# Moving the loads of accumulator addresses in a graph-network kernel

## The chip, the cores and the metric

The kernel runs on one core of one Trainium2 chip. The metric is the device time of one execution in microseconds (us). The kernel before was run three times: 1228.27, 1228.71 and 1229.39, median 1228.71. All rows shown come from one more execution under the profiler. Engines are named as in the profile: PE (TensorE matmul), PEld (TensorE weight load), DVE (VectorE), ACT (ScalarE), POOL (GpSimd), SP (SyncE). A q behind the name (DVEq) is that engine's sequencer, the part that computes addresses, waits for semaphores and hands work to the engine.

## The reference, cut to what matters

There are 3125 nodes with 32 features and 53125 edges, sorted by their target node. Three rounds pass messages along the edges and sum them at the target node:

```
h = relu(layernorm(x))
w = relu(edge_attr_32 @ W1 + b1) @ W2 + b2                     # per edge, 4 x 8 x 8 weights
message = products of h[src], w and the edge's 4 numbers in edge_attr_4
x = x + segment_sum(message, dst) + h @ si                      # stage 1
h = relu(layernorm(x))
a = segment_sum(h[src], dst) / degree                           # stage 2
h1 = relu(a @ W1_l + b1 + h @ W1_r)
y = h1 @ W2_l
x = x + segment_sum(y[src], dst) / degree + b2 + h1 @ W2_r      # stage 3
```

## The kernel before, in words

The edges are cut into 425 tiles of 125, five tiles a group, 85 groups. Because edges are sorted by target, the targets of one group lie in a narrow window of nodes. PE multiplies the messages with a one-hot matrix and leaves a small window of sums in PSUM; DVE adds it to `acc`, a [96, 3173] accumulator in SBUF, at a column that depends on the data. That column has to be brought from SBUF into a register of DVE's sequencer first (`value_load`, or `values_load_multi_w_load_instructions` for several; both appear as TENSOR_LOAD). Behind each load stand, for each address, a register operation and a range check (ISA in the order, FUSED_REGOPS and SEQ_ASSERT in the profile).

Stage 1 (the loop `over_groups`, with `messages` as DVE's part) does one group per step. DVE's queue runs in the order in which it is written: `sum_factor_d` (tile z_d), `add_window` of the group two back (L1030 loads the address, L1035 adds), `times_sh1` (L1086, L1090) of the group one back, `products` (L1062, L1065, L1068), the one-hots of edges `edge_hots` (L1103, L1105), `sum_products` (the reduction L1079), more one-hots. The steps of eight groups at the start, and of those from 68 on, are written out; between them stands a loop whose body is four groups. The edges' one-hots are counted into a compact `adjacency` for the first 75 groups; the last ten groups have none. PE's order in a step is: counts, hidden layer (L772), weights (L786, L788), and last the window of the group one back (L814), which waits for `msg_ready` and for `added`, the add of the window before, since both share one PSUM place. The last tile of weights (L786, L788 again) waits for DVE's products.

Stages 2 and 3 apply the kept adjacency: 15 units of five groups. ACT and DVE widen the adjacency from bytes to bf16 (`widen`; DVE's share is L1168), PE multiplies `parts` (h split into three bf16 parts) with it (`apply`, L858), and DVE adds 15 windows per unit into `acc` (`add_windows`, L1175 loads three addresses at a time, L1185 adds). Each add waits for the one before it by a semaphore. The last ten groups, which have no adjacency, are a batch in two halves of 15 adds each. `over_units` writes out units 0 to 2, loops over units 3 to 11 in a body of three, runs the batch, and writes out units 12 to 14. So there are 17 blocks of 15 adds in each of the two stages, 34 in all (510 adds).

DVE's order in a unit is: widen the next unit, wait for the unit's product (`applied`), then five times: load three addresses, three adds.

Of the kernel before, what the change touches and what calls it, by code (L numbers as in the profile page):

```python
# [92 lines left out]
def gnn(nc, x_in, src_in, dst_tiles_in, dst_groups_in, ef_t_in, sh_in, w1_in, b1_in, w2_in, si0_in, si1_in,  # L93
        sage1_in, sage1_b_in, sage2_in, sage2_b_in, const_in, columns_in, out):
    ctx = ExitStack()
    with ctx:
# [426 lines left out]
        def _(act):  # L523
# [151 lines left out]
            for ph in (1, 2):  # L675
# [31 lines left out]
                over_units(act, unit, lambda copy_next=copy_next: over_batches(act, n_pass, copy_next), BEFORE + 1)  # L707
# [16 lines left out]
        def _(pe):  # L724
# [40 lines left out]
            for ph in range(3):  # L765
# [81 lines left out]
                else:  # L847
                    def apply(u, c, again, ph=ph):
# [34 lines left out]
                    pe.wait_ge(parts_ready[ph - 1], 1)  # L883
                    over_units(pe, apply, lambda sum_batch=sum_batch: over_batches(pe, n_pass, sum_batch))
# [20 lines left out]
        def _(dve):  # L905
# [205 lines left out]
            def messages(group):  # L1111
# [3 lines left out]
                if group(-2) is not None:  # L1115
                    add_window(group(-2))
# [4 lines left out]
                sum_products(group(0))  # L1121
                edge_hots(group(0), 1)
# [4 lines left out]
            for ph in range(3):  # L1127
                if ph == 0:
# [13 lines left out]
                    for k in range(BLOCKS // TURNED):  # L1142
                        a, z = k * TURNED, (k + 1) * TURNED
                        dve.wait_ge(sums_turned[0], k + 1)
                        got = psum[:TILE, k, 0:TURNED * ROWS].rearrange("p (b r) -> p b r", r=ROWS)
                        scalars = x[:, a:z, 0:MUL]
# [5 lines left out]
                        vec.tensor_scalar(degree[:, a:z], got[:, :, DEG], 1.0, None, ALU.max)  # L1152
                    layernorm_relu(1, xc, sq)
                    vec.reciprocal(inv[:, :], degree[:, :]).then_inc(inv_ready, 1)
                else:
                    top, mid, lowest = (parts[:, :, k * FEAT:(k + 1) * FEAT] for k in range(PARTS))
                    vec.memset(parts[:, :, ROWS:128], 0.0)
                    dve.wait_ge(h_ready[1] if ph == 1 else y_ready, 1)
                    done(vec.tensor_copy(top, h[:, :, :]))
                    done(vec.tensor_tensor(xc[:, :, :], h[:, :, :], top, ALU.subtract))  # L1160
                    done(vec.tensor_copy(mid, xc[:, :, :]))
                    vec.tensor_tensor(lowest, xc[:, :, :], mid, ALU.subtract).then_inc(parts_ready[ph - 1], 1)
# [8 lines left out]
                    def add_windows(windows, rows, row, g0, sem_of, before, after=None, ph=ph):  # L1171


                        for g in range(UNIT):
                            _, at = nc.values_load_multi_w_load_instructions(  # L1175
                                row[0:1, bass.ds((g0 + g) * NQ, NQ)], engines=(mybir.EngineType.DVE,), min_val=0,
                                max_val=NODES)
                            for q, (tiles, off, w) in enumerate(QS):
                                m = g * NQ + q
                                if after is not None and m == 0:  # L1180
                                    dve.wait_ge(*after)
                                elif before is not None or m:
                                    dve.wait_ge(sem_of[ph - 1], (0 if before is None else before) + m)
                                to = acc[0:rows, bass.ds(at[q], w)]
                                vec.tensor_tensor(to, to, windows[0:rows, g, off:off + w], ALU.add  # L1185
                                                  ).then_inc(sem_of[ph - 1], 1)
# [129 lines left out]
```

## Time and profile before

| | us |
|---|---|
| median of 3 runs | 1228.71 |
| profiled execution, whole | 1229.46 |
| its span, first to last instruction | 1227.2 |
| DVE busy | 798.3 (65%) |
| PE busy | 683.4 (56%) |
| ACT busy | 553.9 (45%) |
| POOL busy | 517.2 (42%) |
| chain that ended last: DVE, DVEq, issue | 42%, 26%, 24% |

The busy share is a mean over three stages that have little in common. The view of stretches splits it; the chain says which engine's sequence ended last, and its part "DVEq" is time in which DVE's sequencer, not its lanes, was at work. "issue" is time in which an engine waited for nothing that the profile shows.

### The profile page before, as it was taken

To read this page: it belongs to the slowest core of one execution; us is meant where nothing else is said; L and a number is where in the kernel's file an instruction comes from. 1 tells how busy PE (TensorE), PEld (TensorE's weight loads), DVE (VectorE), ACT (ScalarE), POOL (GpSimd) and SP (SyncE) were. 2 spreads that over 40 slices of the span, in tenths; PEclk is the share of its full clock that TensorE was granted. 3 is DMA by queue.
4 is the path that set the end of the run, shared out by engine and by line. 5 is a ranking of instruction groups with operands and counts; after the bars stand their busy time and mean duration, and the time that the engine had idled before them with its cause. 6 is when DMAs were issued, how large, how long until landed. Compare 5 with 4: busy or idle time off the path is not lost.

```text
span 1227.2 us, 19579 instructions
## 1 busy us (share of the span) xinstructions
PE 683.4 (56%) x3836; PEld 423.9 (35%) x3837; DVE 798.3 (65%) x2217; ACT 553.9 (45%) x1486; POOL 517.2 (42%) x565
## 2 busy tenths in 40 slices
PE   2676777777777777777768443432314733231322
PEld 1533444444444444444435432221312622121311
DVE  6299999999999999999998843223223433222133
ACT  3266666666666666666665253342113533332200
POOL 3376666666666666666776057200000375000000
PEclk9589888888888888888887666665566666665665
DMA  2111111111111111111111020000000000000000
GB/s 91 21 24 23 22 21 21 21 21 21 21 21 21 21 21 21 21 21 21 23 26 21 1 63 13 5 0 1 1 1 0 17 14 11 1 1 0 1 1 13
DMA packets 27953, 21.21 MB, mean 17 GB/s; under 512 B 12490, under 2 KB 26965, under 8 KB 27800
## 3 DMA queue, kind: packets, MB, share of 16 engines
q0 software_dynamic: 16800, 8.64, 4.6%
q1 hardware_dynamic: 9724, 10.17, 3.4%
q10 hardware_dynamic: 1372, 1.82, 0.5%
q14 instruction: 42, 0.34, 0.1%
q8 instruction: 15, 0.25, 0.1%
HBM read 18.96 MB, written 1.61 MB: 17 GB/s over the span
## 4 chain that ended last, share of the span: by engine, by line
DVE 42%; DVEq 26%; issue 24%; PE 6%; DMA 1%; SPq 0%; ACT 0%; ACTq 0%
DVEq L1175 18%; DVE prod L1068 7%; DVE acc L1185 7%; DVE column_hot L1105 6%; DVE row_hot L1103 4%; DVE prod L1065 3%; DVE msg L1079 3%; DVEq L1185 2%; DVE prod L1062 2%; DVEq L1030 2%; DVE dprod L1042 1%; DVE msg L1090 1%; DVE z_d L1048 1%; PE psum L858 1%; PE psum L895 1%
## 5 line engine op out<-in xcount | busy, mean ns | idle before, releaser
L490 POOL DMA_INDIRECT gath<-table,src_slot x425 | 411.5, 968 | 254.5 <-ACT src_slot L561 124.9
L1185 DVE TENSOR_TENSOR acc<-acc,psum 96x20 f32 (+3 forms) x510 | 85.9, 168 | 322.1 <-issue 264.9
L858 PE MATMUL psum<-piece,parts 125*128 125x260 bf16 x750 | 142.3, 374 | 251.8 <-DVE piece L1168 230.5
L681 ACT CAST piece<-adjacency 128x1300 bf16 (+1 forms) x120 | 144.3, 1271 | 227.5 <-PE psum L858 227.5
L630 ACT CAST adjacency<-psum 128x500 f32 (+3 forms) x225 | 116.9, 519 | 201.8 <-PE psum L801 199.4
L858 PEld LDWEIGHTS psum<-piece,parts 125*128 125x128 bf16 x750 | 96.3, 132 | 296.7 <-DVE piece L1168 237.9
L1079 DVE TENSOR_REDUCE msg<-prod 125x240 f32<-125x1920 f32 x85 | 182.1, 2143 | 1.0
L788 PE MATMUL psum<-w,hid 64*125 64x256 f32 x850 | 171.2, 429 | 0.0
L801 PE MATMUL psum<-column_hot,row_hot 125*128 125x500 bf16 (+1 forms) x375 | 137.4, 438 | 44.1 <-DVE column_hot L1105 42.9
L786 PE MATMUL psum<-bias_rows,bias_ones 64*125 64x256 bf16 x425 | 88.3, 344 | 112.9 <-DVE prod L1068 112.9
L1105 DVE TENSOR_SCALAR column_hot<-columns,key 125x500 bf16<-125x500 int16 (+1 forms) x375 | 128.3, 342 | 0.0
L515 POOL DMA_INDIRECT batch_rows<-table,batch_src x100 | 94.4, 944 | 61.5 <-DVEq L1192 31.6
L620 ACT ACTIVATE z_v<-gath,sh_all 125x24 f32<-125x24 f32 x425 | 112.9, 308 | 2.0 <-DVE prod L1068 2.0
L786 PEld LDWEIGHTS psum<-bias_rows,bias_ones 64*125 64x125 bf16 x425 | 39.8, 153 | 201.3 <-DVE prod L1068 144.4
L592 ACT ACTIVATE distance<-const,dst_rel 125x48 f32<-125x48 f32 x425 | 104.0, 322 | 0.0
L814 PEld LDWEIGHTS psum<-hot,msg 125*96 125x96 f32 x850 | 99.7, 193 | 8.5 <-DVE msg L1090 5.2
L814 PE MATMUL psum<-hot,msg 125*96 125x48 f32 x850 | 99.5, 272 | 4.9 <-DVE msg L1090 4.9
L1068 DVE TENSOR_TENSOR prod<-psum,z_v 125x960 f32<-125x960 f32 x85 | 97.3, 1145 | 0.0
L772 PE MATMUL psum<-ef,w 128*128 128x375 f32 x170 | 95.0, 650 | 1.4 <-ACT hid L587 1.4
L1103 DVE TENSOR_SCALAR row_hot<-columns,src_p 125x128 bf16<-125x128 int16 x375 | 95.3, 254 | 0.0
L788 PEld LDWEIGHTS psum<-w,hid 64*125 64x125 f32 x850 | 91.9, 226 | 9.5 <-issue 4.8
L506 POOL MEMSET acc<- 96x3173 f32 x2 | 5.5, 2740 | 182.4 <-PE psum L891 176.3
(139 smaller groups left out, 644.6 us busy)
## 6 DMA issues: line engine op xcount, KB each, us to landing
gath<-table,src_slot POOLq DMA_INDIRECT x425, 2.4
ef<-in_ef_t_dram SPq DMA_DIRECT2D x85, 46.9 KB
ef<-in_ef_t_dram SPq DMA_DIRECT2D x85, 31.2 KB
batch_rows<-table,batch_src POOLq DMA_INDIRECT x100, 2.4
table<-h ACTq DMA_DIRECT2D x3, 390.6 KB
inv_deg<-inv_row SPq DMA_DIRECT2D x1, 1171.9 KB, 7.4
sh_all<-in_sh_dram SPq DMA_DIRECT2D x1, 830.1 KB
x<-in_x_dram SPq DMA_DIRECT2D x1, 390.6 KB
```

Of the source, the lines that this page charges most:

```text
L490: pool.indirect_dma_start(out=gath[r][:, t, :], out_offset=None, in_=tables[0], in_offset=bass.IndirectOffsetOnAxis(ap=src_slot[r][:, t:t ...
L681: nc.scalar.copy(piece[p][:, :, :], adjacency[:, bass.ds(u * UNIT, UNIT), p * PIECE * CW: (p + 1) * PIECE * CW]).then_inc(act_pieces[ph - ...
L788: last = nc.tensor.matmul(weights_ps[s][:, t, :], hid[s][half:half + HID0, at * TILE:(at + 1) * TILE], w2[half:half + HID0, :], start=Fals ...
L801: last = nc.tensor.matmul(counts_ps[:, 0:BLOCKS * w], row_hot[s][:, t, :], column_hot[s][:, t, 0:BLOCKS * w], start=(t == tiles[0]), stop= ...
L814: last = nc.tensor.matmul(window_ps, msg[s][:, t, :], hot[r][:, t, :], start=(t == 0), stop=(t == GROUP - 1))
L858: last = nc.tensor.matmul(applied_ps[c], parts[:, p * PIECE + b, :], piece[p][0:TILE, :, b * CW:(b + 1) * CW], start=(p == 0 and b == 0), ...
L1068: vec.tensor_tensor(prod[:, :, 3:6, :, :].rearrange("p t m o i -> p t (m o i)"), w[:, :, 128:192].rearrange("p t (m n) -> p t m n", m=1).t ...
L1079: vec.tensor_reduce(msg[s][:, :, 0:SUMS].rearrange("p t (c o) -> p t c o", c=PATHS), prod[:, :, :, :, :], AX_X, ALU.add).then_inc(products ...
L1103: vec.tensor_scalar(row_hot[s][:, t, :], columns[:TILE, 0:128], src_p[:, bass.ds(i * GROUP + t, 1)], None, ALU.is_equal)
L1105: last = vec.tensor_scalar(column_hot[s][:, t, 0:BLOCKS * w], columns[:TILE, 0:BLOCKS * w], key_of[:, bass.ds(i * GROUP + t, 1)], None, AL ...
L1175: _, at = nc.values_load_multi_w_load_instructions(row[0:1, bass.ds((g0 + g) * NQ, NQ)], engines=(mybir.EngineType.DVE,), min_val=0, max_v ...
L1185: vec.tensor_tensor(to, to, windows[0:rows, g, off:off + w], ALU.add).then_inc(sem_of[ph - 1], 1)
```

## The change

In stage 1 the load of the address is a function of its own (`place`), and `add_window` with its load stands behind `sum_products` instead of behind `sum_factor_d`. In stages 2 and 3 one load brings all 15 addresses of a unit (`places`), ahead of the wait for `applied`, and the 15 adds follow in one chain. Around the batch, PE applies unit 12 before the batch, ACT widens unit 13 before it, and DVE widens unit 13 at its start. The split of h into `parts` is done in five pieces, and PE waits for each piece. A memset and a reciprocal stand ahead of the second layernorm.

```
-                over_units(act, unit, lambda copy_next=copy_next: over_batches(act, n_pass, copy_next), BEFORE + 1)
+                over_units(act, unit, lambda copy_next=copy_next: over_batches(act, n_pass, copy_next), BEFORE + 2)
...
                         for p in range(PIECES):
+                            if not again and c == 0:
+                                pe.wait_ge(parts_ready[ph - 1], p + 1)
...
-                    pe.wait_ge(parts_ready[ph - 1], 1)
-                    over_units(pe, apply, lambda sum_batch=sum_batch: over_batches(pe, n_pass, sum_batch))
+                    over_units(pe, apply, lambda sum_batch=sum_batch: over_batches(pe, n_pass, sum_batch), BEFORE + 1)
...
-            def add_window(group, behind=False):
+            def place(group):
+
+                return dve.value_load(base_row[0:1, bass.ds(group.i, 1)], min_val=0, max_val=NODES)
+
+            def add_window(group, at, behind=False):
...
-                at = dve.value_load(base_row[0:1, bass.ds(i, 1)], min_val=0, max_val=NODES)
                 dve.wait_ge(summed, n + 1)
...
                 sum_factor_d(group(0))
-                if group(-2) is not None:
-                    add_window(group(-2))
                 if group(-1) is not None:
                     times_sh1(group(-1))
                 products(group(0))
                 edge_hots(group(0), 0)
                 sum_products(group(0))
+                if group(-2) is not None:
+                    add_window(group(-2), place(group(-2)))
                 edge_hots(group(0), 1)
...
                     def end(group, j):
-                        add_window(group(-2))
                         times_sh1(group(-1))
-                        add_window(group(-1), behind=True)
+                        add_window(group(-2), place(group(-2)))
+                        add_window(group(-1), place(group(-1)), behind=True)
...
+                    for p in range(PIECES):
+                        a, z = p * PIECE, (p + 1) * PIECE
+                        done(vec.tensor_copy(top[:, a:z, :], h[:, a:z, :]))
+                        done(vec.tensor_tensor(xc[:, a:z, :], h[:, a:z, :], top[:, a:z, :], ALU.subtract))
+                        done(vec.tensor_copy(mid[:, a:z, :], xc[:, a:z, :]))
+                        vec.tensor_tensor(lowest[:, a:z, :], xc[:, a:z, :], mid[:, a:z, :], ALU.subtract
+                                          ).then_inc(parts_ready[ph - 1], 1)
...
+                    def places(row, g0):
+
+                        _, at = nc.values_load_multi_w_load_instructions(
+                            row[0:1, bass.ds(g0 * NQ, ADDS)], engines=(mybir.EngineType.DVE,), min_val=0,
+                            max_val=NODES)
+                        return at
+
+                    def add_windows(windows, rows, at, sem_of, before, ph=ph):
+
+
+                        for m in range(ADDS):
+                            g, (tiles, off, w) = m // NQ, QS[m % NQ]
...
-                        if not (known and u == UNITS - 1):
+                        if not (known and u in (BEFORE, UNITS - 1)):
                             widen(u + 1, True)
+                        at = places(q_row0, u * UNIT)
                         dve.wait_ge(applied[ph - 1], u * PIECES + PIECES)
...
+                            at = places(q_row, v * BATCH + k * UNIT)
                             dve.wait_ge(batch_summed[ph - 1], nb * HALVES + k)
...
+                    def middle(batch=batch, move=move, widen=widen):
+
+                        widen(BEFORE + 1, True)
+                        over_batches(dve, n_pass, batch, move)
```

First place: DVE's queue in the loop of stage 1, one group. acc is the accumulator, psum in L1035 the window; msg are messages, prod the products, z_d a small factor. Before:

```order
L1048 TENSOR_REDUCE z_d<-dprod 125x40 [waits d_read]
L1030 TENSOR_LOAD base_row
L1030 ISA x2
L1035 ISA [waits summed]
L1035 TENSOR_TENSOR acc<-acc,psum 96x48
L1086 TENSOR_TENSOR msg<-msg,sh_all 125x5x24 [waits products_summed]
L1090 TENSOR_TENSOR msg<-msg,sh_all 125x5x8
L1062 TENSOR_TENSOR prod<-psum,gath 125x5x128 [waits weights_ready,factors_ready,d_ready]
```

After, the same queue from the reduction L1083 (it was L1079) on:

```order
L1083 TENSOR_REDUCE msg<-prod 125x5x48 [waits weights_read,summed]
L1030 TENSOR_LOAD base_row
L1030 ISA x2
L1039 ISA [waits summed]
L1039 TENSOR_TENSOR acc<-acc,psum 96x48
L1107 TENSOR_SCALAR row_hot<-columns,src_p 125x128
```

The load, its checks and the add moved from between z_d and the two multiplications of msg to the place behind the long reduction; z_d is now followed by the multiplications at once.

Second place: DVE's queue in the loop of stage 2, the start of a unit; piece is the widened adjacency, q_row the row of addresses. Before, with the first three of its adds:

```order
L1168 ISA [waits applied1]
L1168 COPY piece<-adjacency 128x1300
L1205 REGISTER_ALU
L1175 ISA [waits applied1]
L1175 TENSOR_LOAD q_row
L1175 ISA x6
L1183 REGISTER_ALU
L1185 ISA [waits sums_added1]
L1185 TENSOR_TENSOR acc<-acc,psum 96x20
```

After:

```order
L1177 ISA [waits applied1]
L1177 COPY piece<-adjacency 128x1300
L1182 ISA
L1182 TENSOR_LOAD q_row
L1182 ISA x30
L1218 REGISTER_ALU
L1193 REGISTER_ALU [waits applied1]
L1197 ISA [waits sums_added1]
L1197 TENSOR_TENSOR acc<-acc,psum 96x20
```

One load with 30 register operations and checks stands where five loads with six each stood between the adds, and the wait for the unit's product (applied1) moved from ahead of the load to behind it.

Third place: PE's queue at the end of stage 1, whose order is unchanged; it shows what the window of sums waits for. The wait `added` is signalled by DVE's add (L1035 before, L1039 now).

```order
L786 MATMUL psum<-bias_rows,bias_ones 125x256 [waits weights_read]
L788 MATMUL psum<-w,hid 125x256
L814 MATMUL psum<-hot,msg 96x48 [waits added,hot_ready,msg_ready]
L814 MATMUL psum<-hot,msg 96x48 x4
L778 REGISTER_ALU
L786 MATMUL psum<-bias_rows,bias_ones 125x256 [waits weights_read,hid_ready]
```

Nothing moved on PE here; what moved is the instruction on DVE that ends the wait of L814.

## Rows read from the trace of the kernel before

**Rows 1.** Stretches: us; busy us (count) of PE, PEld, DVE, ACT, POOL; clock, DMA, GB/s.

```profile
57.00:691.00 634.00, 471.94 (x2654) 270.13 (x2652) 603.22 (x1513) 384.95 (x1315) 399.04 (x413) 0.84 0.12 21
717.80:943.40 225.60, 72.45 (x460) 50.76 (x457) 64.50 (x275) 68.31 (x60) 43.56 (x47) 0.62 0.03 4
977.50:1213.20 235.70, 69.24 (x434) 47.99 (x432) 64.46 (x275) 62.50 (x53) 43.74 (x47) 0.61 0.02 4
```

**Rows 2.** Waits of DVE: what waited for what, us in total, times, longest.

```profile
DVE acc L1185 <- issue: 264.9, 166, 5.1
DVE acc L1035 <- issue: 25.6, 81, 0.5
```

**Rows 3.** Timeline of DVE in stage 1: start, us, instruction, idle before it.

```profile
304.99 2.14 DVE L1079 TENSOR_REDUCE msg<-prod 125x240 f32<-125x1920 f32 x1
307.05 0.24 DVE L1103 TENSOR_SCALAR row_hot<-columns,src_p 125x128 bf16<-125x128 int16 x1
...
308.45 0.28 DVE L1048 TENSOR_REDUCE z_d<-dprod 125x40 f32<-125x120 f32 x1
309.05 0.20 DVE L1035 TENSOR_TENSOR acc<-acc,psum 96x48 f32 x1 [0.31 <-issue]
309.20 0.28 DVE L1086 TENSOR_TENSOR msg<-msg,sh_all 125x120 f32<-125x120 f32 x1
```

**Rows 4.** Timeline of PE in the same group.

```profile
304.28 0.32 PE L786 MATMUL psum<-bias_rows,bias_ones 64*125 64x256 bf16 x1 [2.12 <-DVE prod L1068]
...
305.11 0.97 PE L814 MATMUL psum<-hot,msg 125*96 125x48 f32 x10
```

**Rows 5.** Stretches of about one group each in stage 1, columns as in rows 1.

```profile
291.00:298.60 7.60, 7.60 (x40) 4.61 (x40) 7.30 (x20) 4.79 (x16) 4.74 (x5) 0.66 0.12 21
298.60:306.40 7.80, 4.65 (x34) 2.66 (x33) 7.39 (x20) 4.68 (x16) 4.80 (x5) 1.00 0.12 21
```

**Rows 6.** The address loads: ns min/median/max, first and last start.

```profile
L1030 DVEq TENSOR_LOAD <-base_row x85: 300/306/318, 71.4 to 688.6; - x85
...
L1175 DVEq TENSOR_LOAD <-q_row x170: 739/745/766, 716.1 to 1210.7; - x170
```

**Rows 7.** Timeline of DVE in stage 2, columns as in rows 3.

```profile
746.74 0.78 DVE L1185 TENSOR_TENSOR acc<-acc,psum 96x20 f32 x3 [1.61 <-issue]
...
752.09 0.17 DVE L1185 TENSOR_TENSOR acc<-acc,psum 96x12 f32 x1
...
759.86 0.78 DVE L1185 TENSOR_TENSOR acc<-acc,psum 96x20 f32 x3 [1.78 <-issue]
...
871.17 0.78 DVE L1185 TENSOR_TENSOR acc<-acc,psum 96x20 f32 x3 [1.77 <-issue]
```

**Rows 8.** Timeline of DVE in stage 3, in and around its loop.

```profile
1011.11 0.78 DVE L1185 TENSOR_TENSOR acc<-acc,psum 96x20 f32 x3 [1.59 <-issue]
...
1055.32 1.51 DVE L1168 CAST piece<-adjacency 128x1300 bf16 x1 [3.01 <-issue]
1059.43 0.78 DVE L1185 TENSOR_TENSOR acc<-acc,psum 96x20 f32 x3 [2.60 <-PE psum L858]
...
1141.55 0.78 DVE L1185 TENSOR_TENSOR acc<-acc,psum 96x20 f32 x3 [2.13 <-issue]
```

**Rows 9.** DMA queues between 1051 and 1060 us: packets, MB, share.

```profile
q14 instruction: 4, 0.03, 1.3%
```

**Rows 10.** Timeline of DVE in the batch of stage 2.

```profile
881.10 0.74 DVE L1185 TENSOR_TENSOR acc<-acc,psum 32x20 f32 x3 [5.06 <-issue]
...
904.57 0.75 DVE L1185 TENSOR_TENSOR acc<-acc,psum 32x20 f32 x3 [1.78 <-issue]
```

**Rows 11.** Groups of DVE instructions by shape: busy us, mean ns, idle before.

```profile
L1160 DVE TENSOR_TENSOR xc<-h,parts 125x800 f32<-125x800 f32 x2 | 2.0, 992 | 0.1
...
L1276 DVE TENSOR_TENSOR h<-h,inv 125x160 f32<-125x160 f32 x5 | 1.6, 324 | 0.2
```

**Rows 12.** Timeline of PE at the end of stage 1.

```profile
689.01 1.83 PE L814 MATMUL psum<-hot,msg 125*96 125x48 f32 x10 [3.05 <-DVE msg L1090]
```

More of the change, by code:

```diff
@@ L1151, in _ @@
                                                    .rearrange("p b (m o) -> p b m o", m=3), ALU.add))
-                        vec.tensor_scalar(degree[:, a:z], got[:, :, DEG], 1.0, None, ALU.max)
+                    vec.memset(parts[:, :, ROWS:128], 0.0)
+                    vec.reciprocal(inv[:, :], degree[:, :]).then_inc(inv_ready, 1)
                     layernorm_relu(1, xc, sq)
-                    vec.reciprocal(inv[:, :], degree[:, :]).then_inc(inv_ready, 1)
+                    dve.wait_ge(h_ready[1], 1)
                 else:
                     top, mid, lowest = (parts[:, :, k * FEAT:(k + 1) * FEAT] for k in range(PARTS))
[L1157 to L1162, printed above, removed]
+                    if ph == 2:
+                        dve.wait_ge(y_ready, 1)
+                    for p in range(PIECES):
[5 more added lines that the diff above has]
+                                          ).then_inc(parts_ready[ph - 1], 1)
                     def widen(u, again, ph=ph):
@@ L1169, in widen @@
                                                                       3 * PIECE * CW]).then_inc(dve_pieces[ph - 1], 1)
[L1171 to L1186, printed above, removed]
+                    def places(row, g0):
[6 more added lines that the diff above has]
+                            g, (tiles, off, w) = m // NQ, QS[m % NQ]
+                            if before is not None:
+                                dve.wait_ge(sem_of[ph - 1], before + m)
+                            elif m:
+                                dve.wait_ge(sem_of[ph - 1], m)
+                            to = acc[0:rows, bass.ds(at[m], w)]
+                            vec.tensor_tensor(to, to, windows[0:rows, g, off:off + w], ALU.add
+                                              ).then_inc(sem_of[ph - 1], 1)
                     dve.wait_ge(counts_kept, n_pass * (KEPT * NQ))
@@ L1198, in _, with unit, batch @@
                     batch_adds = dve.snap(n_pass * (BATCHES * HALVES * ADDS))
[L1200 removed]
+                    def unit(u, c, again, ph=ph, widen=widen, add_windows=add_windows, places=places):
                         known = isinstance(u, int)
[L1203 removed]
+                        if not (known and u in (BEFORE, UNITS - 1)):
                             widen(u + 1, True)
+                        at = places(q_row0, u * UNIT)
                         dve.wait_ge(applied[ph - 1], u * PIECES + PIECES)
                         if known and u == BEFORE:
[L1207 to L1208 removed]
+                            dve.wait_ge(batch_sums[ph - 1], batch_adds)
+                            add_windows(applied_ps[c], ROWS, at, late_added, None)
                         elif known and u > BEFORE:
[L1210 removed]
+                            add_windows(applied_ps[c], ROWS, at, late_added, (u - BEFORE) * ADDS)
                         elif known and u == 0:
[L1212 removed]
+                            add_windows(applied_ps[c], ROWS, at, sums_added, None)
                         else:
[L1214 to L1216 removed]
+                            add_windows(applied_ps[c], ROWS, at, sums_added, u * ADDS)
+                    def batch(v, nb, ph=ph, add_windows=add_windows, places=places):
                         dve.wait_ge(batch_free[ph - 1], nb)
@@ L1228, in batch @@
                             before = dve.snap(nb * (HALVES * ADDS) + ((BATCHES - 2) * HALVES + k) * ADDS)
+                            at = places(q_row, v * BATCH + k * UNIT)
                             dve.wait_ge(batch_summed[ph - 1], nb * HALVES + k)
[L1230 removed]
+                            add_windows(batch_ps[k], FEAT, at, batch_sums, before)
                             dve.wait_ge(batch_sums[ph - 1], before + ADDS)
@@ L1245, in move @@
                         dve.wait_ge(moved[ph - 1], j * 5 + 5)
-                    over_units(dve, unit, lambda batch=batch, move=move: over_batches(dve, n_pass, batch, move))
+                    def middle(batch=batch, move=move, widen=widen):
+                        widen(BEFORE + 1, True)
+                        over_batches(dve, n_pass, batch, move)
+                    over_units(dve, unit, middle)
                     dve.wait_ge(late_added[ph - 1], (UNITS - BEFORE) * ADDS)
```

9 lines of the change are left out of this document (1 added, 8 removed).

## The prediction

> **What bounds the kernel now.** I read the stretches first [rows 1]. In stage 1 (634 us, 85 groups, 7.46 us each) DVE is busy 603 of 634 us and PE 472: DVE is the bound, and only what shortens DVE's sequence counts. In the adds of stages 2 and 3 (226 and 236 us) no engine is busy a third of the time, so something that is not an engine's work sets the pace. The waits of DVE say what [rows 2]: 264.9 us before the adds L1185 and 25.6 us before the add L1035 are "issue", DVE idle with nothing to wait for but its own sequencer. The source view of the loads [rows 6] puts a TENSOR_LOAD right there. So stages 2 and 3 are bound by DVE's sequencer, one instruction behind the other.
>
> **Stage 1: the load goes behind the reduction.** Now the load stands behind z_d, a reduction of 0.28 us; z_d ends at 308.73, the add starts at 309.05, 0.31 us idle [rows 3]. In the new place the load (0.31) and its checks run while the reduction of 2.14 us runs, so their cover is some four times as long as the idle time they cause now; without cover they would cost what they cost now. 81 such stretches are 25.6 us [rows 2]. Back-to-back instructions also overlap by 0.08 us (the reduction would end at 307.13, the next starts at 307.05 [rows 3]); where DVE idles, that is lost, and it comes back 84 times, 6.7 us. The add itself only changes place. At the end of the stage the last two windows on PE follow each other where one ran early before: one window more in the chain, 1.83 us [rows 12]. Sum -25.6 - 6.7 + 1.8 = -30.5.
>
> What becomes late: PE's window waits for the add before it. It started at 305.11, 0.9 us after the products [rows 4]; now it waits until the reduction is through (307.05) and the add too, 307.3, so 2.2 us later. Queued behind it are the counts of the next group, the hidden layer and the weights that DVE's next but one products need. A full-clock group has 4.65 us of PE work [rows 5], the new period is about 7.1, so PE still waits at the end of each step rather than DVE; ACT's factors and POOL's gathers hang on the counts too, both busy under two thirds [rows 1]. I take 0 for this.
>
> **Stages 2 and 3: the price of a block of 15 adds.** Loading one address takes 306 ns, three 745 [rows 6]: 220 ns for each more, so 15 take 306 + 14 x 220 = 3.38 us. Nothing before shows a load of 15. Its bounds are the load of three (0.745, if more came free) and five of them (3.73); I take the line through both rows, since two points that rise by the number of addresses are nearer to it than to either end. Over 34 blocks the ends are 34 x 2.64 = 90 us less and 34 x 0.35 = 12 us more.
> The Trainium skill, "Runtime: NRT & Kernel Launch", section "Instruction fetch mechanics", puts such a register load at about 200 ns a register even in bulk; by it 15 would take 3.0 us, and the sum would be 13 us lower. The measured 220 decides.
> The 30 checks are not saved. Three adds take 0.78 us and the idle stretch before them 1.61 [rows 7]; less the load of 0.745 that leaves 0.288 for each address, and 15 x 0.288 = 4.32 stays. The adds are a chain by semaphore, 0.305 from start to start (0.78 is two steps and 0.17), so 15 take 4.44 us.
> - Written-out units: before 5 x (0.78 + 1.61) = 11.95, after 3.38 + 4.32 + 4.44 = 12.14. Slightly dearer, since four adds that stood behind a load now wait for the chain. Four such units in each stage: +1.6. Units 0 and 12 come out even: unit 12 loses a widening ahead of its load, and in unit 0 the split of h takes longer. That split's 4 instructions of about 0.99 become 20 of about 0.32 [rows 11], 2.4 us more, which the new load, no longer waiting for PE's product, pays back.
> - Looped units: an idle stretch is 1.78 [rows 7], 0.17 more for register arithmetic in each of five groups; after, it is paid about twice. 12.14 + 0.4 = 12.54 each, 112.9 for nine. Before, stage 2's loop ran from 752.26 to 871.95 = 119.7 [rows 7]: -6.8. Stage 3's ran from 1011.89 to 1142.33 = 130.4 [rows 8]: -17.5.
> - Why stage 3's loop is 10.7 us longer on the same code: at its jump back DVE idled 3.01 us before the widening and 2.60 before the add (1055.32 and 1059.43 [rows 8]), and just then 4 packets of instructions were fetched [rows 9]. 0.03 MB in 4 packets is 8 KB each. The body before has 269 instructions, and the gap between the stalls, three instructions behind the loop's head, says that a packet ends there; so the body touched one packet too many to stay resident, in this loop only. I counted the new positions: the body has 245 instructions, and in both stages its ends keep 20 and more instructions from the next such edge. I take both jumps of stage 3 as free; it is 10 of the 17.5.
> - The batch: from the loop's end at 871.95 to its last add at 905.32 is 33.4 us [rows 7, 10]. After: the load starts when the one-hot compare is handed over, about 876.0 (881.10 - 5.06 [rows 10]) or up to 1 us earlier, and beside PE's sums instead of behind them; 8.1 + 4.4 twice ends at about 901. -4.3 to -5.1; I take -4.7, twice, -9.4.
> PE's earlier unit 12, ACT's earlier widening and the moved memset and reciprocal lie beside DVE's chain or change places in it: 0.
>
> **Sum.** -30.5 + 1.6 - 6.8 - 17.5 - 9.4 = -62.6. From the profiled execution's 1229.46 that is 1166.9; the median of the runs lies 0.75 lower, so 1166 us.
>
> **Rivals.**
> 1. PE comes late in stage 1 in its slow stretches. At clock 0.66 PE was busy 7.60 of 7.60 us [rows 5], more than the new period, and the window now starts 2.2 us later. For: a slow group ends PE's step behind DVE's. Against: the next group at full clock (4.65) makes it up, and the stage's mean is 472 of 634 busy [rows 1], 5.6 a group. If DVE waited 1 us in every tenth group and half of the ten short last groups gained nothing, 10 us are lost: 1176.
> 2. The instruction fetch stays, in one loop or the other: 10 us of the 17.5 are not gained, 1176. For: positions are counted, not seen. Against: the margin of 20 instructions.
> 3. The load cannot start under the reduction. Then the add idles there as it did here, and stage 1 gains nothing: 1197. Against: idle before the add is 0.31 [rows 3], less than load and checks, so part of them runs under z_d today.
> 4. Addresses beyond the third come cheaper: half way to the lower end, 1121.
> 5. Slower: TensorE's clock falls to its low level (1.2 GHz) through stage 1. The place is the window that waits; the price is PE's work at 0.5, 2 x 4.65 = 9.3 us a group against 7.46, 75 x 1.84 = 138 us, less the 32 gained later: about 1335. It beats the gain only when a group takes 0.4 us longer than now (32 / 85), that is when about four fifths of the stage run at the low level; now the mean is 0.84 [rows 1], a third. For: in 298.60 to 306.40 PE ran at 1.00, idled 2.12 before 304.28 [rows 4], and all its waiting of a step now falls into one gap. Against: that gap, about 2.3 us at full clock, is no longer than the one it has now.
> The Trainium skill, "TensorE: Matmul & The Clock Gate", section "What's actually happening", says that the low level is the default and recent activity releases the high one; by that rule gathering PE's idle time in one place is what could bring the drop, and the time would be that of this rival. The trace agrees so far: 0.62 and 0.61 in the two stages in which PE idles most [rows 1].
>
> **Chances.** Forecast 0.66 (its own range 1157 to 1174), rival 1 0.11, 2 0.07, 3 0.04, 4 0.05, 5 0.04, and 0.03 for others. The range from 1150 to 1183 takes in the forecast, rivals 1 and 2 and part of the unknown price of the load (0.2 us either way per block is 7). About 0.2% (2.5 us) can be told from no change. Faster: all but rival 5 and a little, 0.94; the same 0.01; slower 0.05.
>
> **What would show it.** In stage 1 the idle time before the add gone and z_d followed by the multiplications within 0.2 us, the group near 7.1 us; no DVE wait on the weights. The load of 15 at 3.4 us, blocks of 12.1 and 12.5 us, no fetch of instructions in either loop, both loops 113 us. It is wrong if the load of 15 is off the line, if DVE waits for PE's weights, or if 5-us gaps stand at a jump back.

## The result, and the profile after

The changed kernel takes 1140.03 us (median of four; 1138.95 to 1144.15) against 1228.71 before: 0.928 of the time, with an interval of 0.926 to 0.931. A fourth run of the kernel before took 1301.11 us, a slow one, and is left out of the 1228.71 and of the ratio. The forecast was 1166 with a range from 1150 to 1183: the sign was right, and the time lies 10 us below the range. The profiled execution took 1140.49 us, its span is 1138.3.

The stretches answer to [rows 1]; the columns are those of that group.

```profile
57.00:653.30 596.30, 455.46 (x2654) 268.50 (x2653) 588.78 (x1513) 371.41 (x1315) 432.57 (x413) 0.87 0.13 23
683.50:884.80 201.30, 74.02 (x451) 51.29 (x449) 64.51 (x275) 66.27 (x58) 42.49 (x46) 0.65 0.03 4
922.90:1124.20 201.30, 72.69 (x425) 49.68 (x423) 64.51 (x275) 60.29 (x51) 42.52 (x46) 0.62 0.03 4
```

Stage 1 is 38 us shorter with the same number of DVE instructions: DVE is idle 7.5 us in it, where it was idle 31. The adds of the two later stages took 225.6 and 235.7 us; they now take 201 each, with DVE's busy time unchanged, so the gain is all idle time. The waits of DVE (what waited for what, us in total, times, longest) answer to [rows 2]:

```profile
DVE acc L1197 <- issue: 152.3, 23, 8.1
DVE acc L1197 <- PE psum L860: 59.5, 11, 6.6
...
DVE prod L1066 <- PE psum L788: 6.4, 3, 4.8
DVE acc L1039 <- PE psum L814: 3.8, 2, 2.1
```

In stage 1 "issue" before the adds is gone from the list. What is left there is 3.8 us of waiting for the last windows of PE and 6.4 for its weights. In the later stages the idle time before the adds (212 us in 34 stretches) is still the bulk; where PE is named in it, it had mostly been done long before, as the experiments show. The timeline of DVE for one step of stage 1 (start, us, instruction) answers to [rows 3]:

```profile
303.48 0.33 DVE L1109 TENSOR_SCALAR column_hot<-columns,key 125x500 bf16<-125x500 int16 x1
303.74 2.13 DVE L1083 TENSOR_REDUCE msg<-prod 125x240 f32<-125x1920 f32 x1
305.81 0.18 DVE L1039 TENSOR_TENSOR acc<-acc,psum 96x48 f32 x1
305.92 0.24 DVE L1107 TENSOR_SCALAR row_hot<-columns,src_p 125x128 bf16<-125x128 int16 x1
...
307.45 0.28 DVE L1052 TENSOR_REDUCE z_d<-dprod 125x40 f32<-125x120 f32 x1
307.65 0.27 DVE L1090 TENSOR_TENSOR msg<-msg,sh_all 125x120 f32<-125x120 f32 x1
```

The add starts 0.06 us before the reduction's recorded end, with no idle time, and from the start of z_d to the start of the multiplication it is 0.20 us instead of 0.75 (the add stood between them). The source view of the load in this step shows where it ran:

```profile
L1030 DVEq TENSOR_LOAD <-base_row x1: 309/309/309, 303.2 to 303.2; - x1
L1030 DVEq SEQ_ASSERT  x1: 23/23/23, 303.8 to 303.8; - x1
```

It is written behind the reduction, but it began at 303.2 and was over before the reduction began at 303.74: the sequencer was ahead of the lanes and ran it while they still had one-hots to do. So it is in 72 of the 85 groups, with a lead of 0.54 to 0.70 us; in most of the last ten steps, which have no one-hots in front of the reduction, the load starts 0.02 us after it.

The surprise stands in the source view of the loads (ns min/median/max, first and last start). First all 34 loads of 15 addresses, then two of them, those of unit 4 and of unit 5 in stage 2:

```profile
L1182 DVEq TENSOR_LOAD <-q_row x34: 1540/3385/3404, 677.7 to 1112.0; - x34
...
L1182 DVEq TENSOR_LOAD <-q_row x1: 1568/1568/1568, 725.4 to 725.4; - x1
...
L1182 DVEq TENSOR_LOAD <-q_row x1: 3382/3382/3382, 736.3 to 736.3; - x1
```

The median, 3.385 us, is the forecast's 3.38. But the same instruction also takes 1.54 to 1.57. It does so ten times: in units 0, 4, 8 and 12 of each stage and in the first half of each batch. The timeline of DVE at units 3, 4 and 5 shows what that is worth:

```profile
720.87 4.38 DVE L1197 TENSOR_TENSOR acc<-acc,psum 96x20 f32 x15 [6.87 <-issue]
725.33 1.51 DVE L1177 CAST piece<-adjacency 128x1300 bf16 x1
731.46 1.38 DVE L1197 TENSOR_TENSOR acc<-acc,psum 96x20 f32 x5 [4.63 <-PE psum L860]
...
744.12 4.38 DVE L1197 TENSOR_TENSOR acc<-acc,psum 96x20 f32 x15 [6.45 <-PE psum L860]
```

From unit 3's adds to unit 4's it is 10.6 us, from unit 4's to unit 5's 12.7; the idle stretch ahead of unit 4 is 1.8 us shorter than the one behind it and 2.2 shorter than the one before.

Where the 89 us came from, by the starts of the last add of each part in the two profiled executions (the end after the last add and units 1 and 2 together changed by under 0.7 us; the half of the forecast's +1.6 that falls to units 1 and 2 is left out with them):

| part | before | after | forecast | measured |
|---|---|---|---|---|
| stage 1 to its last window | 690.98 | 653.25 | -30.5 | -37.7 |
| to unit 0's last add, stages 2, 3 | 36.95, 44.32 | 34.52, 42.50 | 0 | -4.3 |
| loop of stage 2 (units 3 to 11) | 119.70 | 109.92 | -6.8 | -9.8 |
| loop of stage 3 | 130.44 | 110.15 | -17.5 | -20.3 |
| the two batches | 33.39, 32.91 | 26.24, 26.12 | -9.4 | -13.9 |
| units 12 to 14, stages 2, 3 | 38.08, 37.98 | 36.33, 36.15 | +0.8 | -3.6 |

### The profile page after: what moved, and what is told of

It is laid out like the page before. It is cut to its first block, busy times and chain, and to the rows that moved or that the text cites. A ratio compares the mean times of both kernels' runs of the same rounds, so it can differ in the third digit from the quotient of the medians.

```text
span 1138.3 us, 19409 instructions
## 1 busy us (share of the span) xinstructions
PE 677.1 (59%) x3836; PEld 426.7 (37%) x3837; DVE 786.8 (69%) x2248; ACT 540.2 (47%) x1486; POOL 550.7 (48%) x565
## 4 chain that ended last, share of the span: by engine, by line
DVE 43%; issue 24%; DVEq 23%; PE 8%; DMA 1%; SPq 0%; ACT 0%; ACTq 0%
DVEq L1182 15%; DVE acc L1197 8%; DVE prod L1072 8%; DVE column_hot L1109 6%; DVE row_hot L1107 4%; DVE prod L1069 3%; DVEq L1197 2%; DVE prod L1066 2%; PE psum L860 2%; DVEq L1030 2%; DVE dprod L1046 1%; DVE acc L1039 1%; DVEq L1107 1%; DVE msg L1090 1%; DVE msg L1083 1%
## 5 line engine op out<-in xcount | busy, mean ns | idle before, releaser
L490 POOL DMA_INDIRECT gath<-table,src_slot x425 | 445.0, 1047 | 185.4 <-issue 113.5
L860 PE MATMUL psum<-piece,parts 125*128 125x260 bf16 x750 | 151.8, 391 | 217.9 <-DVE piece L1177 203.8
L860 PEld LDWEIGHTS psum<-piece,parts 125*128 125x128 bf16 x750 | 100.3, 137 | 268.4 <-DVE piece L1177 203.7
L1083 DVE TENSOR_REDUCE msg<-prod 125x240 f32<-125x1920 f32 x85 | 181.7, 2137 | 1.0
L814 PE MATMUL psum<-hot,msg 125*96 125x48 f32 x850 | 100.3, 271 | 125.8 <-DVE acc L1039 123.9
L788 PE MATMUL psum<-w,hid 64*125 64x256 f32 x850 | 164.5, 421 | 0.0
L814 PEld LDWEIGHTS psum<-hot,msg 125*96 125x96 f32 x850 | 91.7, 186 | 142.0 <-issue 113.4
L801 PE MATMUL psum<-column_hot,row_hot 125*128 125x500 bf16 (+1 forms) x375 | 130.2, 417 | 12.6 <-ACT adjacency L630 8.8
L1109 DVE TENSOR_SCALAR column_hot<-columns,key 125x500 bf16<-125x500 int16 (+1 forms) x375 | 123.8, 330 | 0.0
L788 PEld LDWEIGHTS psum<-w,hid 64*125 64x125 f32 x850 | 89.3, 218 | 12.7 <-issue 5.2
L772 PE MATMUL psum<-ef,w 128*128 128x375 f32 x170 | 89.7, 617 | 1.4 <-ACT hid L587 1.4
L786 PE MATMUL psum<-bias_rows,bias_ones 64*125 64x256 bf16 x425 | 84.6, 330 | 2.2 <-DVE prod L1072 2.1
L1066 DVE TENSOR_TENSOR prod<-psum,gath 125x640 f32<-125x640 f32 x85 | 68.8, 810 | 6.4 <-PE psum L788 6.4
```

Of the source, the lines that this page charges most:

```text
L490: pool.indirect_dma_start(out=gath[r][:, t, :], out_offset=None, in_=tables[0], in_offset=bass.IndirectOffsetOnAxis(ap=src_slot[r][:, t:t ...
L788: last = nc.tensor.matmul(weights_ps[s][:, t, :], hid[s][half:half + HID0, at * TILE:(at + 1) * TILE], w2[half:half + HID0, :], start=Fals ...
L801: last = nc.tensor.matmul(counts_ps[:, 0:BLOCKS * w], row_hot[s][:, t, :], column_hot[s][:, t, 0:BLOCKS * w], start=(t == tiles[0]), stop= ...
L814: last = nc.tensor.matmul(window_ps, msg[s][:, t, :], hot[r][:, t, :], start=(t == 0), stop=(t == GROUP - 1))
L860: last = nc.tensor.matmul(applied_ps[c], parts[:, p * PIECE + b, :], piece[p][0:TILE, :, b * CW:(b + 1) * CW], start=(p == 0 and b == 0), ...
L1083: vec.tensor_reduce(msg[s][:, :, 0:SUMS].rearrange("p t (c o) -> p t c o", c=PATHS), prod[:, :, :, :, :], AX_X, ALU.add).then_inc(products ...
```

## The experiments

**The two halves of the change alone.** `s1_stage1_alone` puts stage 1's edits into the kernel before; `s23_later_alone` puts stage 1 of the changed kernel back.

```
# s1_stage1_alone, added to the kernel before
                 sum_factor_d(group(0))
-                if group(-2) is not None:
-                    add_window(group(-2))
...
                 sum_products(group(0))
+                if group(-2) is not None:
+                    add_window(group(-2), place(group(-2)))
```

> The kernel before with the change of the first stage alone: the address is loaded and the window added behind the sum over products, and in the stage's end the add goes behind the multiplication. Stages 2 and 3 as before. If the parts add up and the trace's split is right, 37.7 us come from stage 1: 1229 - 38 = 1191 us. The prediction's sum had 30.5: 1198. Rival (the shorter stage 1 shows only because stages 2 and 3 start otherwise): under 30 us, 1200 or more.

> The changed kernel with stage 1 put back as it was before; the loads of 15, the split of h and the other edits of stages 2 and 3 stay. By the trace's split (adds of stage 2 -24.3, of stage 3 -34.5, and +3.5, +4.1 ahead of their first adds) 51 us come from here: 1229 - 51 = 1178 us. The prediction had 32: 1197. If the two parts add up, this gain and that of stage 1 alone make 89 together; if they overlap, more.

Measured: 1190.29 us (0.969 of the kernel before, 0.967 to 0.970) and 1177.49 (0.958, 0.957 to 0.960), beside 1228.79. That is -38.5 and -51.3, together -89.8, against -88.7 for both at once. The parts add up, so each can be explained by itself.

**Where a load begins.** A unit has 15 addresses, 60 bytes. Units 0, 4, 8, 12 and the first half of the batch are those whose row begins at a multiple of 16 bytes. The rival in the first expectation, that the short loads are those of one PSUM bank or one place in the loop, is wrong already by the changed kernel's own trace: there are three banks (`BANKS = 3`), taken in turn, so units 4 and 8 lie in banks 1 and 2, while units 3, 6 and 9, of bank 0, load long; and of the loop's three turns of three units the first has its short load in the second place, the second in the third, and the last has none. The start address is tested by moving the rows in the table and nothing else.

```
# e1_aligned; e2_all_off is the same with the rows beginning at the second integer
-        q_row0 = sb("q_row0", [1, GROUPS * NQ], I32)
+        q_row0 = sb("q_row0", [1, GROUPS // UNIT * 16 + 16], I32)[:, 0:GROUPS // UNIT * 16]
...
-                            row[0:1, bass.ds(g0 * NQ, ADDS)], engines=...
+                            row[0:1, bass.ds(n * 16, ADDS)], engines=...
```

> The changed kernel with the 15 addresses of each unit laid out in rows of 16 integers, so that each load begins at a multiple of 64 bytes from the table's start; everything else is as in the changed kernel. Theory (the start address): a load of 15 that begins at a multiple of 16 bytes takes 1.55 us and any other 3.39; now only units 0, 4, 8, 12 and the batch's first half begin so (60 bytes a unit). Then all 34 loads take 1.55, 24 of them 1.84 us less, and PE's third piece, which ends about 1 us before the adds in the short units of the trace, just keeps out of the way: 24 x 1.84 = 44 us less than the changed kernel, 1096 us. Rival (the place in the loop): the short loads are those of PSUM bank 0, every fourth unit, for a reason that goes with the bank or the turn of the loop; then 10 short and 24 long loads stay, and the time stays at 1140. Second rival (PE next): the loads become short, but the adds wait for PE in most units and less than 20 us comes back.

> The changed kernel with rows of 16 integers of which the addresses take the second to the sixteenth, so that every load begins 4 bytes behind a multiple of 16. Theory (the start address): all 34 loads take 3.39 us, the 10 that are short in the changed kernel get 1.84 longer: 18.4 us more, 1158.5 us, and every block of adds then has the price that the prediction took. Rival (the place in the loop): the loads of units 0, 4, 8, 12 stay at 1.55 us and the time at 1140.

Measured: 1094.19 us (0.891, 0.889 to 0.892) and 1157.87 (0.942, 0.941 to 0.944). The source view of the loads, first of the aligned kernel, then of the shifted one:

```profile
L1183 DVEq TENSOR_LOAD <-q_row x34: 1533/1544/1577, 676.7 to 1067.5; - x34
```

```profile
L1183 DVEq TENSOR_LOAD <-q_row x34: 3381/3386/3397, 676.7 to 1130.1; - x34
```

All 34 are short in the one, all 34 long in the other. The start address decides. The times follow the arithmetic to 2 us: 24 long loads made short gave 45.8 (expected 44), 10 short ones made long cost 17.8 (expected 18.4). That PE would be late next was false: nothing of the expected gain is missing.

**The price of a load by count and place.** A kernel with loads behind the last instruction, of which only durations are read.

```
# t2_load_prices, at the end of DVE's program
+                        for off, n in LOADS:
+                            nc.values_load_multi_w_load_instructions(
+                                q_row0[0:1, off:off + n], engines=(mybir.EngineType.DVE,), min_val=0, max_val=NODES)
```

> The changed kernel with 30 loads of DVE added behind its last instruction, each address with its range check so that it counts as used: 1, 2, 3, 4, 5, 8, 12, 15 and 16 addresses from offsets of 0, 1 and 2 integers into the table, 15 and 16 from offset 4 and 16 from offset 8; only the durations of the loads are read. Theory A (four at a time): from offsets 0, 4 and 8 each full four costs one step and each left over one step: 16 take less than 15, about 1.2 us, 4 about 0.55, 3 take 0.74; from 1 and 2 each address costs 0.22: 15 take 3.39, 16 3.6. Theory B (a cheaper step): from 0, 4 and 8 each address costs 0.09, 16 take more than 15, about 1.63, 3 about 0.48. Theory C (singles up to the next multiple of 16 bytes, fours from there): 15 from offset 1 as from 0, which the long loads speak against.

The source view of the added line, one load at a time: 4, 12, 15 and 16 addresses from offset 0, then 15 and 16 from offset 1 (integers), and 15 from offset 4.

```profile
L1299 DVEq TENSOR_LOAD <-q_row x1: 362/362/362, 1137.7 to 1137.7; - x1
...
L1299 DVEq TENSOR_LOAD <-q_row x1: 857/857/857, 1144.3 to 1144.3; - x1
...
L1299 DVEq TENSOR_LOAD <-q_row x1: 1559/1559/1559, 1148.5 to 1148.5; - x1
...
L1299 DVEq TENSOR_LOAD <-q_row x1: 1096/1096/1096, 1154.3 to 1154.3; - x1
...
L1299 DVEq TENSOR_LOAD <-q_row x1: 3386/3386/3386, 1178.3 to 1178.3; - x1
...
L1299 DVEq TENSOR_LOAD <-q_row x1: 3601/3601/3601, 1185.8 to 1185.8; - x1
...
L1299 DVEq TENSOR_LOAD <-q_row x1: 1555/1555/1555, 1228.3 to 1228.3; - x1
```

Theory A holds: from a multiple of four integers each full four costs one step of 0.245 us ((1096 - 362) / 3), and what is left over costs a step for each: 16 addresses take less than 15, and 15 are the 857 of 12 and three times 0.234. From offset 1 every address costs 0.215 (3601 - 3386), and nothing is caught up at the next multiple of four. From offset 2, 8 bytes in, 15 and 16 are as dear (3.39 and 3.61); from offset 4, 16 bytes in, they are as cheap as from 0. So it is 16 bytes that count. Three addresses are too few to make a four, which is why the loads of three before [rows 6] took 0.74 to 0.77 from every offset. Two values are left unexplained: the second and third of the added loads, 2 and 3 addresses from offset 0, took 0.64 and 2.73 us, where from offsets 1 and 2 the same took 0.53 to 0.54 and 0.74. That was once, and the loads of three of the kernel before show nothing like it. A first form of this kernel, in which nothing used the loaded values, had the loads dropped and ran as the changed kernel once more, in 1140.31 us.

**What stage 1 gained from.** The load stays where it was, only the add moves.

```
# l1_old_load_new_add, against the changed kernel
                 sum_factor_d(group(0))
+                at = place(group(-2)) if group(-2) is not None else None
...
-                    add_window(group(-2), place(group(-2)))
+                    add_window(group(-2), at)
```

> The changed kernel in which stage 1's address is loaded where it was loaded before, ahead of the multiplications, and the window is added in the new place. Theory (cover): the load and its check take DVE's sequencer 0.6 us and only the 0.28 us of the sum behind d covers them, whatever is added there; the idle stretch of 0.31 and the 0.08 of lost overlap come back in 81 groups: 32 us more than the changed kernel, 1172. Rival (the add's place): the stretch came from the add and its wait for PE, which now stand behind the long reduction; then the time stays at 1140. In between, the difference from 1140 is the part that is the load's.

Measured: 1172.21 us (0.954, 0.952 to 0.956), 32 more than the changed kernel, as the theory of the cover had it. DVE's timeline in this kernel, with the idle time in brackets:

```profile
303.96 0.19 DVE L1039 TENSOR_TENSOR acc<-acc,psum 96x48 f32 x1
304.07 0.24 DVE L1107 TENSOR_SCALAR row_hot<-columns,src_p 125x128 bf16<-125x128 int16 x1
...
305.48 0.28 DVE L1052 TENSOR_REDUCE z_d<-dprod 125x40 f32<-125x120 f32 x1
306.07 0.28 DVE L1090 TENSOR_TENSOR msg<-msg,sh_all 125x120 f32<-125x120 f32 x1 [0.31 <-issue]
```

The 0.31 us of [rows 3] stand behind z_d again, now ahead of the multiplication: they belong to the load and not to the add. Stage 1's last window starts at 690.98 before, 684.80 here and 653.25 after, so the load's cover is 31.6 us of the gain and the add's new place 6.2. These 6.2 are net: the stage's end, where two adds now wait for PE, takes back 1.8.

**The instruction fetch.** Waits that are already met are put ahead of the loop of the kernel before, to move its body in DVE's instruction stream.

```
# n20_stage3_moved (ph == 2, 20 waits); n22_stage2_moved (ph == 1, 22 waits)
                     batch_adds = dve.snap(n_pass * (BATCHES * HALVES * ADDS))
+                    if ph == 2:
+                        for _ in range(20):
+                            dve.wait_ge(cleared, ph + 1)
```

> The kernel before with 20 waits that are already met put into DVE's stream ahead of stage 3's loop; they are 10 instructions and move the loop's body from 1987-2255 to 1997-2265, counted from DVE's first. Theory (the fetch): instructions come in packets of 128, the body of 269 touched four packets there (ends at 1990, 2118, 2246) and three are kept; moved, it touches three, the two idle stretches of about 5 us at the jump back go, and the time falls by 10 us to 1219. Rival (the stalls belong to stage 3 for another reason): no change, 1229 or 1 us more.

> The kernel before with 22 such waits ahead of stage 2's loop: 11 instructions, which move its body from 1076-1344 to 1087-1355 and stage 3's to 1998-2266. By the theory of the fetch stage 2's body now touches four packets (ends at 1094, 1222, 1350) and stage 3's three: the stalls go over to stage 2, its loop (last add of unit 2 to last of unit 11) takes 130 us instead of 119.7 and stage 3's 120 instead of 130.4, and the time stays at 1229. Rival: the loops keep their 119.7 and 130.4.

Measured: 1217.75 us (0.991, 0.989 to 0.993), 11.2 less, and 1229.19 (1.000, 0.999 to 1.001). The timelines of DVE at the jump back, first of stage 3 in the kernel with 20 waits, then of stage 2 in the kernel with 22; they answer to [rows 8]:

```profile
1051.19 1.51 DVE L1168 CAST piece<-adjacency 128x1300 bf16 x1 [0.49 <-issue]
1053.24 0.78 DVE L1185 TENSOR_TENSOR acc<-acc,psum 96x20 f32 x3 [0.54 <-issue]
```

```profile
795.42 1.51 DVE L1168 CAST piece<-adjacency 128x1300 bf16 x1 [3.26 <-issue]
799.66 0.77 DVE L1185 TENSOR_TENSOR acc<-acc,psum 96x20 f32 x3 [2.73 <-PE psum L858]
```

In the first the two stalls are gone, and stage 3's loop takes 119.64 us instead of 130.44. (The loop has three turns, so it jumps back twice, and in the kernel before both jumps had both stalls.) In the second they have gone over to stage 2, whose loop takes 131.17 while stage 3's takes 119.69. The row of the instruction queue between 792 and 804 us of the second (packets, MB, share) shows four packets, as in [rows 9]:

```profile
q14 instruction: 4, 0.03, 1.0%
```

The 20 waits are ten instructions, the 22 eleven. Ten instructions that do nothing made the kernel before 11 us faster: the 10 us were a matter of where the body lies.

**The split of h.** It is done whole again, in 4 instructions.

```
# p1_whole_split, against the changed kernel
-                    for p in range(PIECES):
-                        a, z = p * PIECE, (p + 1) * PIECE
+                    for p in range(1):
+                        a, z = 0, BLOCKS
...
-                            if not again and c == 0:
-                                pe.wait_ge(parts_ready[ph - 1], p + 1)
+                            if not again and c == 0 and p == 0:
+                                pe.wait_ge(parts_ready[ph - 1], 1)
```

> The changed kernel with the split of h done again in 4 instructions over all blocks instead of 20 over a fifth each; PE's first piece waits for the whole of it. Theory (DVE's queue): in the changed kernel the first adds of a stage start when unit 0's load and its 15 checks are through (the load starts at 677.69, the adds at 683.55), and the load stands behind the split; 4 x 0.99 instead of 20 x 0.32 with the gaps between is 2.3 us less, PE's five pieces still come in time, and two stages give 4.6 us: 1135.5 us. Rival (PE's early start): PE's first pieces begin 4 us earlier by the split and set the first add; without it 1140 or more.

Measured: 1135.93 us (0.924, 0.923 to 0.926). This interval and that of the changed kernel (0.926 to 0.931) just meet; the traces settle it: up to unit 0's last add it is 32.66 and 40.80 us instead of 34.52 and 42.50. The split in fifths costs about 1.8 us a stage, where the theory had 2.3; DVE's queue sets the first adds, not PE's early start.

**The range checks, and the best version.** The checks are left out in `c1_no_checks` (loads as in the changed kernel) and `c2_no_checks_aligned` (rows of 16). Each address is then no longer tested against 0 and the number of nodes where it is loaded; it is made as a node's number, and where the batch moves it on, a minimum holds it to the number of nodes.

```
-                            max_val=NODES)
+                            max_val=NODES, skip_runtime_bounds_check_because="q_base is held to 0..NODES when it is made")
```

> The changed kernel without the 15 range checks behind each load of stages 2 and 3 (the addresses are held in range where they are made); loads as in the changed kernel, 10 short and 24 long. Theory (PE next): the checks are 15 x 0.273 = 4.1 us of a block in DVE's sequencer, but in the loop the third piece of PE is widened by DVE behind the adds of the unit before and multiplied in 2.6 to 3.4 us, so the first add cannot come less than about 4.8 us behind the last one; of 7.9 us on the average 3.1 go in 11 units of a stage, and the whole 4.1 in five (the batch's halves and units 12 to 14): 54 a stage, 1032 us. Rival (the sequencer alone): 34 x 4.1 = 139 us, 1001.

> The kernel with rows of 16 integers (all loads short) and also without the 15 range checks. Theory (PE next): in the loop PE's third piece sets the first add, as without the checks alone, and the shorter load gives nothing more there; it gives up to 1.84 us in the units without a widening, about 5 in a stage less those where PE is late: some 9 us, 1023. Rival (the sequencer alone): both gains add up, 44 and 139: 957 us.

Measured: 1002.45 us (0.816, 0.815 to 0.817) and 959.03 (0.781, 0.779 to 0.783). The favoured theory missed by 30 and 64 us; the rival was right: 137.6 less without the checks (rival 139), and 43.4 more with the rows aligned (44). DVE's timeline in the loop, first without the checks, then with aligned rows as well:

```profile
718.27 4.37 DVE L1197 TENSOR_TENSOR acc<-acc,psum 96x20 f32 x15 [2.30 <-PE psum L860]
723.13 1.51 DVE L1177 CAST piece<-adjacency 128x1300 bf16 x1 [0.49 <-issue]
726.98 4.37 DVE L1197 TENSOR_TENSOR acc<-acc,psum 96x20 f32 x15 [2.34 <-issue]
```

```profile
710.58 4.37 DVE L1198 TENSOR_TENSOR acc<-acc,psum 96x20 f32 x15 [0.46 <-issue]
715.43 1.51 DVE L1178 CAST piece<-adjacency 128x1300 bf16 x1 [0.49 <-issue]
717.42 4.37 DVE L1198 TENSOR_TENSOR acc<-acc,psum 96x20 f32 x15 [0.48 <-issue]
```

I had taken the widening in front of a block for that block's own. The code says widen(u + 1): it serves the next unit, and PE is a whole unit ahead, so nothing of PE stands between the widening and the adds. The trace named PE in one of the two stretches without checks (2.30), but the next, just as long (2.34), names "issue". With aligned rows a block is adds, widening and about 0.5 us of idle time on either side, about 6.6 us (59.24 / 9), half of the 13.3 before the change (119.70 / 9); that version takes 269 us less than the kernel before.

## Why the prediction missed, point by point

- **The load of 15.** This is the step that failed. The line through 306 and 745 ns [rows 6] gave 3.38, and 24 loads took 3.39; the ten that begin at a multiple of 16 bytes took 1.55. Nothing before could show it, since loads of three have no full four. Rival 4, cheaper addresses beyond the third, was right in kind for ten loads of 34. In the shifted kernel, where all are long, the loops take 113.67 and 113.94 us against the forecast's 112.9, and everything behind stage 1 is 32.3 us shorter than before; the forecast had 62.6 - 30.5 = 32.1. So with loads at the price that the prediction took, that part of the sum holds; that it holds to 0.2 us is luck, since the loops are 1.8 us longer than forecast and the other parts together 2.0 shorter. The missing term is 18 us, ten loads of 1.84 less; it alone takes the forecast below its range, and the 7.2 of stage 1 are most of the rest.
 The prediction cited the Trainium skill, "Runtime: NRT & Kernel Launch", section "Instruction fetch mechanics", for about 200 ns a register even in bulk. The long loads agree (0.215 to 0.22), though the page has the loads in mind that the runtime puts in and these are the kernel's own; 16 addresses in 1.10 us, 0.07 each, do not, and there the measurement decides.
- **Stage 1, the load's cover.** Forecast 25.6 + 6.7 = 32.3, measured 31.6. The size was right, and is shown by the load put back; what covers the load was not. The prediction let it run while the reduction runs, but in the loop it is over before the reduction starts, under the one-hots in front, and only its range check, at 303.8, falls into the reduction. (The reduction is also not four but seven times the idle time of 0.31; it is about four times the 0.6 that load and checks take.)
- **Stage 1, the add's place.** "The add itself only changes place" failed: net of the 1.8 us lost at the stage's end it gained 6.2, so 8.0 in all. Part of it can be read: behind the add the next instruction started 0.15 us later [rows 3], now 0.11, both in the changed kernel and with the old load: 0.04 in some 80 steps, 3 us. The rest, some 5 us, lies mostly in steps among the one-hots of edges that are longer in some groups, and its cause stays open. The 1.8 us at the stage's end came: PE's last two windows follow each other, and both adds wait, 1.76 and 2.09 us, where one did. DVE's timeline there, in the changed kernel:

```profile
650.96 0.20 DVE L1039 TENSOR_TENSOR acc<-acc,psum 96x48 f32 x1 [1.76 <-PE psum L814]
653.25 0.20 DVE L1039 TENSOR_TENSOR acc<-acc,psum 96x48 f32 x1 [2.09 <-PE psum L814]
```

- **Stage 3's fetch.** Forecast 10 of the 17.5 us, measured 10.8 in the loop by moving the body alone. Rival 2 fell: no 5-us stall is left in either loop of the changed kernel.
- **The batch.** Forecast -9.4, measured -13.9; with all loads long it is 28.09 and 27.98 us, -10.2. The rest is the short load of the first half.
- **The split of h.** "Paid back by the new load" held in the sum, with a loss of 1.8 us a stage inside it that could have been avoided, and a short load of unit 0 on top.
- **Rivals 1, 3 and 5.** DVE's wait for weights grew from 4.8 us in one place to 6.4 in three: 1.6 us where rival 1 had 10. Rival 3 had the load not starting under the reduction and the gain lost: mostly it does not start there but half a microsecond earlier, and the gain came. TensorE's granted clock in stage 1 rose from 0.84 to 0.87 instead of falling. The Trainium skill's rule in "TensorE: Matmul & The Clock Gate", section "What's actually happening", that recent activity releases the high level, agrees with the direction: PE is busy 455 of 596 us, 0.76, where it was 472 of 634, 0.74 [rows 1].

## What to carry to other kernels

Where an engine sits idle before short instructions with nothing to wait for, price its sequencer line by line: here the load of the addresses and their range checks took 3.4 and 4.05 us of a block of about 12 us, more than the 4.4 of the adds themselves. Lay tables of addresses out so that each load begins at a multiple of 16 bytes and takes a multiple of four, and put the load where the lanes still have work in front of them: behind the one-hots and the reduction it cost nothing, behind z_d 0.39 us a group. A price fitted through two small counts holds for the regime of those counts; look at the minimum and maximum of a group, not at its median alone. Before naming the next bound, read in the code for which turn of the loop a step works.

## What the runs showed of the hardware that was not expected

- A load into DVE's registers goes four addresses at a time from a multiple of 16 bytes: 16 in 1.10 us against 3.60 from one integer further.
- A range check costs 0.27 us of sequencer time for each address, 137.6 us over 510 addresses; for a block of 15 that is 4.05, more than a long load.
- Ten instructions put ahead of a loop of 269 took 11.2 us off, and eleven ahead of the other one brought the same stall there. Instructions came in packets of 8 KB (four in 0.03 MB); that a body over three of them is kept and one over four is not fits every position tried, but was not shown in any other way.
- The sequencer runs ahead of the lanes: a load written behind a reduction that began at 303.74 us ran from 303.2 on.
